# 64-wide heads: scores on two halves of the array, probabilities times tokens

### Which function is being tuned?

```python
def _L0_xattn_ref(x, context, mask, Wq, Wkv, Wout, b_out):   # first layer
    q = x @ Wq.T
    k, v = jnp.split(context @ Wkv.T, 2, axis=-1)
    ...  # q, k, v: (B, 16, 128, 64)
    sim = jnp.einsum('bhid,bhjd->bhij', q, k) * SCALE
    sim = jnp.where(mask[:, None, None, :], sim, max_neg)
    attn = jax.nn.softmax(sim, axis=-1)
    out = jnp.einsum('bhij,bhjd->bhid', attn, v)
    out = out.transpose(0, 2, 1, 3).reshape(B, Nq, HEADS * DIM_HEAD)
    return out @ Wout.T + b_out

def _L2_xattn_ref(x, latents, ln_m_g, ln_m_b, ln_l_g, ln_l_b, Wq, Wkv, Wout):   # third layer
    x = layer_norm(x, ln_m_g, ln_m_b)
    lat = layer_norm(latents, ln_l_g, ln_l_b)
    q = lat @ Wq
    k, v = jnp.split(jnp.concatenate([x, lat], axis=1) @ Wkv, 2, axis=-1)
    ...  # 128 queries and 256 keys per sequence and head
    attn = jax.nn.softmax(jnp.einsum('bhid,bhjd->bhij', q, k) * scale, axis=-1)
    out = jnp.einsum('bhij,bhjd->bhid', attn, v)
    return out.transpose(0, 2, 1, 3).reshape(b, m, heads * dim_head) @ Wout
```

### What was edited?

In both attentions K isn't padded any more: the two heads of a pair are multiplied with their 64 rows of Q and K each, one after the other, into two banks. Four banks hold scores, one holds projections and one turned probabilities (two, two and two before). Wv Wo is formed once for each head before the first group; V is no longer projected and the head's output no longer turned: the tokens are multiplied by the turned probabilities, and the result by the joined weights. In the third layer the norms' scale and shift are applied to the tokens before they are turned. Q is projected with a factor of -1/8, VectorE takes the minimum, and the exponential subtracts it and sums the row, in one instruction for each sequence; VectorE multiplies the probabilities by the sum's reciprocal. The mask of the first layer is spread over the rows once for each group and added by VectorE instead of a matmul in each step.

```diff
+class TokenNorm(Norm):
+    def __init__(self, nc, ctx, S, name, tag, scale_row, shift_row, twice=False):
...
+        if twice:
+            self.eps = (1.0 + EPS, EPS * EPS)
+    def apply_dve(self, nc, dve, t, u, src):
+        for j in range(GB):
+            ins = nc.vector.scalar_tensor_tensor(self.xn[:, j, :], src(t, j), self.mv[:, j, 0:1], self.scale_row,
+                                                 ALU.subtract, ALU.mult)
+        ins.then_inc(self.centred.sem, 1)
+        dve.wait_ge(self.rstd.sem, self.rstd.at(t))
+        nc.vector.memset(self.spare[:, :], 0.0)
+        dve.wait_ge(self.centred.sem, self.centred.at(t))
+        for j in range(GB):
+            ins = nc.vector.scalar_tensor_tensor(self.tok[:, u, j, :], self.xn[:, j, :], self.rs[:, j:j + 1],
+                                                 self.shift_row, ALU.mult, ALU.add)
+        ins.then_inc(self.normed.sem, 1)
+    def turn_pe(self, nc, pe, t, u, bank, ident):
+        pe.wait_ge(self.normed.sem, self.normed.at(t))
+        for j in range(GB):
+            ins = nc.tensor.transpose(bank[:, j * P:(j + 1) * P], self.tok[:, u, j, :], ident)
+        ins.then_inc(self.turned.sem, 1)
...
+    schedule = []
     for q in range(NQ):
...
+        for n in range(M * NP):
+            step = UM * (n // NP) - 2 - NP + n % NP
+            if step % NQ == q:
+                schedule.append((q, "project", 1 if step < 0 else 0, n))
+        if q == HALF:
+            schedule += [(q, "norm", 1, s) for s in range(2)]
+    UG = len(schedule)
...
-        pj = [ps(f"proj{i}") for i in range(2)]
-        sc = [ps(f"scores{i}") for i in range(2)]
-        pt = [ps(f"turned{i}") for i in range(2)]
+        pj = ps("proj")
+        sc = [ps(f"scores{i}") for i in range(4)]
+        pt = ps("turned")
         po = ps("pv")
         acc = ps("acc")
+        wvT = sb("wvT", [P, M, P])
+        vo = sb("vo", [P, HEADS, P])
         QT = sb("QT", [P, 2, W])
-        KT = sb("KT", [P, 2, 2, GB, NS * P])
-        V = sb("V", [P, 2, GB, NS, 2, DH + 1])
-        prob = sb("prob", [P, 2, W])
+        KT = sb("KT", [P, 2, GB, NS, P])
+        prob = sb("prob", [P, 4, W])
         probT = sb("probT", [P, 2, W])
-        mx = sb("mx", [P, 2, BQ])
-        rs = sb("rs", [P, 2, BQ])
-        on = sb("on", [P, 2, GB, P])
-        onT = sb("onT", [P, 2, W])
+        mn = sb("mn", [P, 2, TU])
+        total = sb("total", [P, 2, TU])
+        rs = sb("rs", [P, 2, TU])
+        uT = sb("uT", [P, 4, TU, P])
...
+                def join_weights(left, right, part, bank):
+                    half = slice(part % 2 * DH, (part % 2 + 1) * DH)
+                    for i in range(4):
+                        m = part // 2 * 4 + i
+                        ins = nc.tensor.matmul(bank[:, i * P:(i + 1) * P], left[half, m, :], right[half, m, :],
                                                start=True, stop=True)
+                    ins.then_inc(prep_ready.sem, 1)
...
+                def project(t, u, n):
+                    m, i = n // NP, n % NP
+                    if n == 1 and NS == 1:
+                        pe.wait_ge(load[u].sem, load_at(t, u))
+                    w, src = (wk, kvT[:, u, :, i - 1, :]) if i else (wq, queries(u))
+                    nc.tensor.matmul(pj[:, :], w[:, m, :], src, start=True, stop=True).then_inc(proj_ready.sem, 1)
+                def scores(t, u, q, last=False):
+                    m, b0 = q // UM, q % UM // 2 * TU
+                    if q % UM == 0:
+                        pe.wait_ge(proj_used.sem, proj_used.at(t, bank_use(place[m * NP + NS], last) + 1))
+                    if masked and (q >= 4 or not isinstance(t, int) or t > 0):
+                        pe.wait_ge(mask_added.sem, mask_added.at(t, q - 2))
+                    elif q >= 4 or not isinstance(t, int) or t > 0:
+                        pe.wait_ge(exp_done.sem, exp_done.at(t, q - 2))
+                    for i in range(TU):
+                        b = b0 + i
+                        for h in range(2):
+                            half = slice(h * DH, (h + 1) * DH)
+                            ins = nc.tensor.matmul(sc[(q + h) % 4][:, i * KL:(i + 1) * KL],
+                                                   QT[half, m % 2, b * P:(b + 1) * P], KT[half, m % 2, b, :, :],
                                                    start=True, stop=True)
...
+                            if i == TU - 1:
+                                ins.then_inc(scores_ready.sem, 1)
+                def turn_probs(t, q, first):
+                    pe.wait_ge(weighed.sem, weighed.at(t, q + 1))
+                    if q >= 1 or not first:
+                        pe.wait_ge(turned_used.sem, turned_used.at(t, q))
+                    for i in range(GB):
+                        ins = nc.tensor.transpose(pt[:, i * P:(i + 1) * P], prob[:, q % 4, i * P:(i + 1) * P],
+                                                  c.ident[:, :])
                     ins.then_inc(turned.sem, 1)
...
+                def pv(t, u, q, first):
+                    b0 = q % UM // 2 * TU
+                    pe.wait_ge(turned_used.sem, turned_used.at(t, q + 1))
+                    if q >= 1 or not first:
+                        pe.wait_ge(pv_used.sem, pv_used.at(t, q))
+                    for i in range(TU):
                         for s in range(NS):
...
+                            k = i * NS + s
+                            ins = nc.tensor.matmul(po[:, i * P:(i + 1) * P], toks[s][:, u, b0 + i, :],
+                                                   probT[:, q % 2, k * P:(k + 1) * P],
                                                    start=s == 0, stop=s == NS - 1)
                     ins.then_inc(pv_ready.sem, 1)
...
+                def project_out(t, q, first):
+                    m, b0, h = q // UM, q % UM // 2 * TU, q % 2
+                    pe.wait_ge(pv_used.sem, pv_used.at(t, q + 1))
+                    if q == 0:
+                        if not first:
+                            pe.wait_ge(x_updated.sem, x_updated.at(t, 0))
                         nc.tensor.matmul(acc[:, :], ones_like(c, bias_row), bias_row, start=True, stop=False,
                                          skip_group_check=True)
...
+                    for i in range(TU):
+                        b = b0 + i
+                        ins = nc.tensor.matmul(acc[:, b * P:(b + 1) * P], uT[:, q % 4, i, :], vo[:, 2 * m + h, :],
+                                               start=False, stop=m == M - 1 and h == 1, skip_group_check=True)
+                    if q == NQ - 1:
...
+                        t2, q2 = after(t, q + 2)
+                        if q % 2 == 0 and q + 2 < NQ:
+                            scores(t, u, q2, last)
+                        elif q % 2 == 0 and not last:
+                            scores(t2, 1 - u, q2)
+                        for k, (step, kind, ahead, h) in enumerate(schedule):
+                            if step != q or (last and ahead):
+                                continue
+                            pe.wait_ge(proj_used.sem, proj_used.at(t, bank_use(k, last)))
+                            if kind == "norm":
+                                norm_turn(t + 1, 1 - u, h)
+                            else:
+                                project(t + 1 if ahead else t, 1 - u if ahead else u, h)
+                        turn_probs(t, q, first)
                         if q >= 1:
...
+                            pv(t, u, q - 1, first)
                         elif not first:
...
+                            pv(t - 1, 1 - u, NQ - 1, False)
+                        if q >= 4:
+                            project_out(t, q - 2, first)
+                        elif q == 3:
+                            project_out(t, 0, first)
+                            project_out(t, 1, first)
+                        elif q < 2 and not first:
+                            project_out(t - 1, NQ - 2 + q, False)
...
+                def exp(t, q):
+                    act.wait_ge(min_done.sem, min_done.at(t, q + 1))
+                    for i in range(TU):
+                        cols = slice(i * KL, (i + 1) * KL)
+                        src = prob[:, q % 4, cols] if masked else sc[q % 4][:, cols]
+                        ins = nc.scalar.activation(prob[:, q % 4, cols], src, ACT.Exp, bias=mn[:, q % 2, i:i + 1],
+                                                   scale=-1.0, accum_out=total[:, q % 2, i:i + 1])
+                    ins.then_inc(exp_done.sem, 1)
+                def copy_probs(t, q):
+                    act.wait_ge(turned.sem, turned.at(t, q + 1))
+                    nc.scalar.copy(probT[:, q % 2, :], pt[:, :]).then_inc(turned_used.sem, 1)
+                def copy_pv(t, q):
+                    act.wait_ge(pv_ready.sem, pv_ready.at(t, q + 1))
+                    nc.scalar.copy(uT[:, q % 4, :, :].rearrange("p b k -> p (b k)"), po[:, 0:TU * P])\
+                        .then_inc(pv_used.sem, 1)
...
```

(122 more changed lines are left out.)

405 lines of the change are left out of this document (162 added, 243 removed).

### What does the profiler show before the change?

The page is one execution under the profiler, slowest core; times in us unless marked ns, Lnnn a source line. Parts: engine busy times, 40 slices in busy tenths (PEclk is TensorE's granted clock), DMA queues, the critical chain, the costliest instruction groups (busy, mean ns, idle before and its releaser), DMA issues. The chain is left out here.

```text
span 3281.2 us, 57850 instructions
## 1 busy us (share of the span) xinstructions
PE 2848.1 (87%) x19974; PEld 2442.3 (74%) x19974; DVE 1831.0 (56%) x5200; ACT 1620.2 (49%) x2896; POOL 538.5 (16%) x549
## 2 busy tenths in 40 slices
PE   7999999657989993999389999999999944999967
PEld 5888888425888883999368888888888822888857
DVE  3444444696777872344245555554555587666644
ACT  4555555454444441444156565565565544555521
POOL 0000000000223323111350320320300001011115
PEclk9999999757989996999799999999999955999979
DMA  5333345000000004677440220230100000000016
GB/s 202 129 129 129 129 169 213 14 0 14 19 19 30 22 22 137 213 217 216 125 139 5 71 68 5 71 123 5 14 1 1 1 0 7 8 21 20 14 47 183
DMA packets 110647, 242.37 MB, mean 74 GB/s; under 512 B 14721, under 2 KB 53408, under 8 KB 110252
## 3 DMA queue, kind: packets, MB, share of 16 engines
q1 hardware_dynamic: 81052, 204.06, 17.6%
q0 software_dynamic: 29328, 34.77, 4.4%
HBM read 94.98 MB, written 144.70 MB: 73 GB/s over the span
## 5 line engine op out<-in xcount | busy, mean ns | idle before, releaser
L845 DVE TENSOR_REDUCE L_mx<-L_scores 128x2 f32<-128x512 f32 (+1 forms) x384 | 265.4, 691 | 465.2 <-PE L_scores L671 464.8
L671 PE MATMUL L_scores<-L_KT,L_QT 128*128 128x128 f32 (+1 forms) x2048 | 402.6, 329 | 3.6 <-issue 3.6
L696 PE MATMUL L_pv<-L_V,L_probT 128*128 128x65 f32 x3072 | 385.8, 269 | 1.1 <-DVE L_on L863 1.1
L696 PEld LDWEIGHTS L_pv<-L_V,L_probT 128*128 128x128 f32 x3072 | 373.2, 192 | 1.4 <-issue 1.4
L671 PEld LDWEIGHTS L_scores<-L_KT,L_QT 128*128 128x128 f32 x2048 | 314.7, 192 | 48.8 <-issue 30.7
L852 DVE TENSOR_TENSOR L_prob<-L_scores,L_mx 128x512 f32<-128x512 f32 x384 | 265.6, 692 | 39.9 <-DVE L_mx L845 2.3
L1471 PE MATMUL L_scores<-L_Kx,L_QT 128*128 128x128 f32 x2048 | 280.0, 281 | 4.8 <-ACT L_Kx L1597 3.0
L682 PEld LDWEIGHTS L_turned<-ident,L_prob 128*128 128x128 f32 x1536 | 181.3, 141 | 133.4 <-issue 72.8
L1471 PEld LDWEIGHTS L_scores<-L_Kx,L_QT 128*128 128x128 f32 x2048 | 268.1, 197 | 12.7 <-DVE L_prob L1694 4.1
L1604 ACT COPY L_probT<-L_turned 128x512 f32<-128x512 f32 x256 | 150.0, 586 | 255.2 <-PE L_turned L1481 254.8
L804 ACT COPY L_probT<-L_turned 128x512 f32<-128x512 f32 x384 | 225.9, 588 | 96.7 <-PE L_turned L682 93.7
(11 more groups left out here) (366 smaller groups left out, 5026.6 us busy)
## 6 DMA issues: line engine op xcount, KB each, us to landing
moe_rows_out<-zeros SPq DMA_DIRECT2D x8, 5376.0 KB, 27.7
moe_rows_in<-zeros SPq DMA_DIRECT2D x8, 4608.0 KB, 15.1
top_rows_in<-zeros SPq DMA_DIRECT2D x8, 4352.0 KB, 15.7
L1f_w_up<-in_L_w SPq DMA_DIRECT2D x79, 256.0 KB, 3.0
L1f_w_dn<-in_L_w SPq DMA_DIRECT2D x79, 256.0 KB, 3.4
L1f_xs<-moe_rows_in SPq DMA_DIRECT2D x79, 144.0 KB, 2.2
moe_rows_out<-L1f_ys POOLq DMA_DIRECT2D x79, 128.0 KB, 3.4
L3f_xs<-top_rows_in SPq DMA_DIRECT2D x23, 272.0 KB, 2.8
```

The source lines that it names most:

```text
L671: ins = nc.tensor.matmul(bank[:, b * KL:(b + 1) * KL], QT[:, m % 2, (b0 + b) * P:(b0 + b + 1) * P], KT[:, m % 2, h, b0 + b, :], start=not ...
L696: ins = nc.tensor.matmul(po[:, b * (DH + 1):(b + 1) * (DH + 1)], probT[:, q % 2, col:col + P], V[:, m % 2, b0 + b, s, h, :], start=s == 0, ...
L845: nc.vector.tensor_reduce(mx[:, q % 2, :], view, AX.X, ALU.max).then_inc(max_done.sem, 1)
```

### How fast was the old version?

| what | value |
|---|---|
| time, median of 3 runs | 3283.81 us (3281.42 to 3293.49) |
| profiled execution: its own time / its span | 3282.85 us / 3281.2 us |
| busy over the span: PE / PEld / DVE / ACT / POOL | 87% / 74% / 56% / 49% / 16% |
| first attention, 160 to 500 us: PE / DVE / ACT busy, granted clock | 335.73 / 158.06 / 191.88 us of 340, 0.99 |
| third attention, 1650 to 2050 us: PE / DVE / ACT busy, granted clock | 389.58 / 206.99 / 240.56 us of 400, 1.00 |
| score matmuls (L671) first and last start | 28.3 us and 2621.8 us, over both attentions |

### What did the forecast say?

It took TensorE to bound both attentions, with a new VectorE-ScalarE loop after the change; steps of about 4.35 and 3.15 us save 128 x 0.27 + 256 x 0.65 = 200 us, less small give-backs: 3090 us, range 3000 to 3170.

### Did it help?

Run time went down by 5.5%.

| what | before | after |
|---|---|---|
| time, median | 3284.81 us (3281.42 to 3293.49, 4 runs) | 3106.41 us (3097.92 to 3116.19, 4 runs) |
| ratio | | 0.9454, 95% interval 0.942 to 0.9488 |
| span of the profiled execution | 3281.2 us | 3103.2 us |
| first attention, first to last score pass | 575.0 us | 538.2 us |
| third attention, first to last score pass | 964.7 us | 814.8 us |

What follows compares the result with a forecast made beforehand.

Steps and rivals of the forecast that it cites:

- two heads on two halves overlap: Third attention's scores: if both halves stream together, four 256-wide passes fall from 0.21 to about 0.11 us each.
- 256 x 0.65 = 166 us: Third attention: 256 steps shortened by 0.65 us each, from 3.8 to about 3.15 us.
- 0.36 us a step for the passes left out: Third attention: 4 passes and 1 go, 2 are added, at 0.12 us a narrow pass: 0.36 us a step.
- 0.40 us for the scores: Third attention: 0.4 us more a step if the two halves really stream together.
- the wider product with the tokens costs nothing more: Both attentions: weight load sets the pitch of narrow passes, so the wider product with the tokens adds no time.
- the weight load sets that pitch: Narrow passes on TensorE: 65 columns cost 125 ns, paced by the weight load; a narrow pass was priced at 0.12 us.
- The loop between ScalarE and VectorE in the first attention: First attention: exponential, reciprocal and weighing, next minimum, next exponential were to take 4.3 us a step.
- the short exponentials: Loop's exponentials on ScalarE: estimated 390 ns for 128 columns, 470 ns for 256.
- the hand-offs: Loop between VectorE and ScalarE: about 0.5 us a step allowed in the first attention, 0.4 in the third.
- Its half-array scores stay at the weight-load pitch: First attention: 64-row scores were to keep the weight-load pitch, with no saving from the halves counted.
- the norm turns through one bank: Norm turns through the single projection bank: to give back about 1 us in each of 14 groups.
- the joined weights: Joining the weights: to give back a few us.

Runs made afterwards that it cites:

- the heads apart: Changed kernel with the second head's scores moved behind the turning of the probabilities in the same step: 3304.94 us, ratio 1.0051 to the kernel before.
- the heads one after the other: Changed kernel with a pair's score matmuls ordered all sequences of the first head, then all of the second, instead of alternating: 3118.98 us, ratio 0.9475.

### Why was the prediction right, and where its terms were off?

The forecast was 3090 us, 3000 to 3170, faster; the measured time is 3106.41 us, 178 us less than before by the spans. The third attention gave 150 us of it, 76 by passes left out and 74 by scores formed side by side on the two halves of the array; the first attention gave 37 us, where TensorE no longer sets the pace. Point by point:

**The two half-array products of a pair run side by side: the main cause, with the passes left out.** Holding that TensorE bounds the third attention and that two heads on two halves overlap was right. A single run tells it: with nothing changed but the second head's scores moved behind the transposes, the kernel took 3304.94 us, a ratio of 1.0051 to the kernel before, so without the overlap the whole change would have been a small loss. Half the array alone brings nothing: with 64-row scores in the third attention as the only edit, the kernel before became 78 us slower, because its 256-wide passes stayed 216 ns apart and each group of four cost 0.29 us more at its edges. Side by side eight such passes end in 1.07 us, where four alone need 1.06. The Trainium skill, "TensorE: Matmul & The Clock Gate", Part 3, says that matmuls in different row groups run concurrently. The Trainium skill's table "Why this matters for your kernels" on the same page says that a single matmul over 32 rows takes the time of one over 128. The trace agrees on both, for 64 rows: a pass lasts 376 against 379 ns, and the distance from pass to pass is 216 ns either way.

**The third attention, predicted 256 x 0.65 = 166 us, measured 150 us.** The forecast's two terms, 0.36 us a step for the passes left out and 0.40 us for the scores, add up to 195 us; it charged 166 by taking a step of 3.15 us instead of the 3.05 us that they give, without a reason, so that the 166 came near is in part luck. Both terms were too large. Putting the 768 narrow passes back cost 75.9 us there, so they were worth 99 ns each and not the 120 ns priced from the busy time of a group, whose last pass overlaps what follows: 0.30 us a step instead of 0.36. The rest, 150 - 76 = 74 us or 0.29 us a step, is what the half-array scores gave. The halving itself was forecast well, four passes a step from 0.86 to 0.43 us; what was put at nothing is going over to the half array and back, 0.29 us a pair or 0.14 us a step. That leaves 0.29 us a step, 74 us. The parts add up: 964.7 us before, 76 less for the passes, 74 more for the half array used alone, is 963 us, and the kernel with the heads apart took 963.5, closer than single executions can vouch for. That the wider product with the tokens costs nothing more was nearly right: its eight passes take 0.90 us from start to start instead of 0.84. This lies inside the 150 us. Whether the weight load sets that pitch, as the forecast says, no run took apart.

**The loop between ScalarE and VectorE in the first attention, predicted about 4.3 us, measured 3.94 us a turn.** The mechanism is as forecast: exponential, reciprocal, weighing, mask, minimum, next exponential. The estimates of the short exponentials held (391 and 481 ns against 390 and 470); the hand-offs were mis-sized: the durations add up to 3.80 us, so a turn of 3.94 us leaves 0.14 us for all of them together where 0.5 was allowed. Taking the minimum before the weighing opened the loop and gave 39 us in all, 26 of them in the first attention, whose steps then took 4.00 us at TensorE's pace (4.15 in the forecast). With the loop closed, 256 further passes there cost 5.8 us of the 25 that a pass of 99 ns would cost on the path. Over the whole attention a step is 538.2/128 = 4.20 us instead of 4.49, 36.8 us less in all, 35 predicted. The agreement owes much to chance: 128 turns of 3.94 us are only 504 us, the other 34 us stand in one to three longer steps of each group of 16, which the forecast didn't have there; and the step before was put at 4.6 us from a 300 us window, where the whole attention gives 4.49.

**The step that failed: "Its half-array scores stay at the weight-load pitch".** In the first attention the 128-wide passes stood 112 ns apart before, 0.89 us for the eight of a head. Now they start in pairs 7 ns apart, a pair every 112 ns, though each has a weight load of 188 ns of its own, and the sixteen of two heads end in 1.10 us, about 68 ns each. So the overlap of the halves doubles the rate of narrow passes too. It changed little, as the loop and not TensorE sets the pace there; but with the heads one after the other the same passes took 1.64 us and the first attention 14.8 us more.

**The costs at the edges, about 14 us for the norm turns through one bank and a few for the joined weights.** The stretches outside the two attentions grew by 2.6 + 5.6 + 0.5 = 8.7 us. The waits at the norm turns are inside the attentions and were not measured by a run of their own; the prediction's sum had them beside the steps. That sum, 3284 less 200 plus 14 and a few, ends near 3100 us, not at the 3090 us forecast.

### What carries over to other kernels?

Products over 64 rows pay only if two of them, on different halves, are issued next to each other (here into different banks; one bank was not tried). Alone they have the pitch of the padded product, 216 ns a pass of 256 columns, and each group costs 0.29 us more for going over to the half array and back, so place both heads together before dropping the padding, and count the change-overs. Whether longer groups spread that cost was not tried. Price a removed pass by the distance between starts in a timeline (105 ns for 65 columns and 112 ns for 128 here; put back, a pass cost 99 ns) and not by the busy time of a group of them (125 ns). When TensorE's share is cut, write down the chain that VectorE and ScalarE hand to each other and look for a link that needn't be in it: one exchange of two operations was worth 39 us.

### What did the runs show of the hardware?

Half the array alone is neither faster nor slower from pass to pass: 216 ns for 256 columns over 64 rows and over 128. Going over costs 0.09 us ahead of the first pass, 0.10 us between the first and the second, and 0.09 us behind the last. With these 0.29 us the 74 us of the 64-row scores alone and the 149 us of the heads apart come out within 2 us. What makes them up inside the engine was not taken apart.

Two heads whose passes come one whole head after the other still overlap: four 256-wide passes of the first head and four of the second end in 1.08 us, as when they alternate. With eight and eight passes of 128 columns the overlap was partial, 1.64 us against 1.10. By the starts of the single passes the second head's first pass starts in both cases beside the pass four places ahead of it in the program, 13 or 6 ns after it. How far TensorE looks ahead, or what ends the overlap, was not tried.

An exponential with a row sum is followed by an instruction that reads the accumulator, 188 to 209 ns. It begins about 0.1 us before the exponential ends and ends about 0.1 us into the next one: four 128-column exponentials of 0.39 us start 0.38 to 0.40 us apart, so a row sum kept on ScalarE costs little beyond cutting the exponential into short ones.
